# Biases carried by a constant feature and an altered weight matrix, instead of bias products

**Profiler page.** The page is one execution under the profiler, slowest core; times in us unless marked ns, Lnnn a source line. Parts: engine busy times, 40 slices in busy tenths (PEclk is TensorE's granted clock), DMA queues, the critical chain, the costliest instruction groups (busy, mean ns, idle before and its releaser), DMA issues.

```text
span 73.0 us, 1504 instructions; the slowest of 8 cores (72.4 to 73.0 us)
## 1 busy us (share of the span) xinstructions
PE 66.9 (92%) x430; PEld 55.6 (76%) x430; DVE 53.9 (74%) x197; ACT 53.1 (73%) x178; POOL 44.8 (61%) x95
## 2 busy tenths in 40 slices
PE   3997899999999999999999999998998999998910
PEld 2765799799999889988999887664567886896900
DVE  3578969988399410505677599999999999999650
ACT  3453645467999978999988894687758587988820
POOL 6585299995748702671633733533377599979950
PEclk9999999999999999999999999999999999999999
DMA  0669782000000000000000000000000000001232
GB/s 1 88 227 128 193 284 117 9 9 0 0 0 0 0 0 4 0 9 0 0 0 0 0 0 0 0 0 0 0 0 9 4 0 0 0 4 36 72 108 72
DMA packets 2624, 2.51 MB, mean 34 GB/s; under 512 B 428, under 2 KB 2360, under 8 KB 2616
## 3 DMA queue, kind: packets, MB, share of 16 engines
q1 hardware_dynamic: 2472, 2.35, 12.8%
q10 hardware_dynamic: 144, 0.07, 0.3%
HBM read 1.89 MB, written 0.52 MB: 33 GB/s over the span
## 4 chain that ended last, share of the span: by engine, by line
PE 54%; DVE 24%; DMA 7%; SPq 3%; POOL 3%; issue 3%; ACT 2%; POOLq 1%; DVEq 0%
PE bank L935 10%; PE bank L948 10%; DMA col<-in_cols 7%; PE bank L800 6%; PE bank L783 5%; DVE silu L1419 5%; DVE bank L1423 4%; SPq L296 3%; PE bank L896 3%; DVE silu L1437 3%; DVE h_y L1442 3%; PE bank L886 2%; PE bank L942 2%; POOL hq L432 2%; PE bank L965 2%
## 5 line engine op out<-in xcount | busy, mean ns | idle before, releaser
L391 POOL TENSOR_TENSOR rstd<-var_eps,minus_half 128x2 f32<-128x2 f32 x16 | 11.3, 709 | 17.0 <-ACT junk L509 14.8
L935 PE MATMUL bank<-x1T,w_ff 128*128 128x256 f32 x32 | 9.2, 385 | 0.0
L1038 PE MATMUL bank<-ones 128*128 128x256 bf16 x48 | 7.6, 326 | 1.2 <-DVE ones L1460 1.2
L948 PE MATMUL bank<-hidT,w_centred 128*128 128x256 f32 x32 | 8.4, 380 | 0.0
L427 POOL TENSOR_TENSOR h_y<-silu,h_inv 128x352 f32<-128x352 f32 x8 | 6.4, 797 | 2.9 <-DVE h_inv L1433 2.5
L1038 PEld LDWEIGHTS bank<-ones 128*128 128x128 bf16 x48 | 5.5, 117 | 2.6 <-DVE ones L1460 1.2
L571 ACT ACTIVATE hidT<-bank,col 128x256 f32<-128x256 f32 x16 | 7.1, 478 | 0.2
L992 PE MATMUL bank<-wgT,vT 128*128 128x352 f32 x16 | 6.3, 476 | 0.2
L1013 PE MATMUL bank<-wdT,hT 128*128 128x129 f32 (+1 forms) x48 | 6.3, 277 | 0.0
L935 PEld LDWEIGHTS bank<-x1T,w_ff 128*128 128x128 f32 x32 | 5.6, 190 | 0.9
L948 PEld LDWEIGHTS bank<-hidT,w_centred 128*128 128x128 f32 x32 | 5.6, 190 | 0.9 <-ACT hidT L571 0.2
(11 more groups left out here) (167 smaller groups left out, 190.9 us busy)
## 6 DMA issues: line engine op xcount, KB each, us to landing
w_rows<-in_w_fp SPq DMA_DIRECT2D x1, 560.0 KB, 7.2
w_ff<-in_w_ffn SPq DMA_DIRECT2D x1, 512.0 KB, 7.7
out_y<-y_out SPq DMA_DIRECT2D x8, 64.0 KB, 1.6
x_in<-in_x SPq DMA_DIRECT2D x3, 128.0 KB, 3.5
w_at<-in_w_attn SPq DMA_DIRECT2D x1, 192.0 KB, 3.7
x_in<-in_x ACTq DMA_DIRECT2D x1, 64.0 KB, 2.3
x_in<-in_x SPq DMA_DIRECT2D x1, 64.0 KB, 2.1
w_at<-in_w_attn SPq DMA_DIRECT2D x1, 64.0 KB, 6.9
```

Source lines behind the costliest of these rows:

```text
L391: pool.tensor_tensor(of_group(rstd[n], g), of_group(var_eps[n], g), minus_half[:, :], ALU.pow).then_inc(rstd_ready[n], 1)
L935: nc.tensor.matmul(hid_psum[g][c], w_ff[:, c * P:(c + 1) * P], x1T[g], start=True, stop=True).then_inc(hid_done[c], 1)
L948: last = nc.tensor.matmul(s_psum[g], w2[:, c * D:(c + 1) * D], hidT[g][c][:, :, :], start=False, stop=c == HC - 1)
L1038: nc.tensor.matmul(bank[b][:, 0:GN], ones3[:, 0:P], ones3[:, :], start=True, stop=True)
```

**Starting point.**

| quantity | before |
|---|---|
| time, median of 3 runs | 76.84 us (76.31 to 76.88) |
| profiled execution: time | 74.75 us |
| profiled execution: span of the slowest core | 73.0 us |
| busy: TensorE matmul | 66.9 us, 92%, 430 instructions |
| busy: VectorE | 53.9 us, 74%, 197 instructions |
| busy: ScalarE | 53.1 us, 73%, 178 instructions |
| busy: GpSimd | 44.8 us, 61%, 95 instructions |
| granted TensorE clock, every core | 1.000 |

**Task.**

```python
def _layernorm(x): return (x - mean(x)) / sqrt(var(x) + eps)          # no gain, no shift

def attention_block(x, Wq, bq, Wk, bk, Wv, bv, Wo, bo, W1, b1, W2, b2, g1, beta1, g2, beta2):
    x = x + linear_attention(x)     # Q = elu(x@Wq+bq)+1, K = elu(x@Wk+bk)+1, V = x@Wv+bv,
                                    # 16 heads of 8; (Q (K^T V)) / (Q sum(K) + eps) @ Wo + bo
    x = layer_norm(x, g1, beta1)
    return layer_norm(x + relu(x @ W1 + b1) @ W2 + b2, g2, beta2)

def fp4_block(x, w_gate, w_up, w_down):      # inputs and weights rounded to FP4 in blocks of 16
    return fp4_linear(silu(fp4_linear(x, w_gate)) * fp4_linear(x, w_up), w_down)

x = x + _layernorm(attention_block(_layernorm(x)))
x = x + _layernorm(fp4_block(_layernorm(x)))          # x is 16 x 512 x 128
```

**Change tried.** The 128 features of a normalised token sum to zero, so feature 127 is minus the sum of the others and carries nothing of its own. It is replaced by a one. In each of the three weight matrices row 127 is replaced by the bias, and the old row 127 is subtracted from rows 0 to 126: `last_rows` spreads it over a PSUM bank by two products, and VectorE adds that bank to the weights (`augment`). The bias products, the splitting of the biases and the picking matrices are gone. The residual is uT times a centred matrix that rebuilds feature 127 and brings in `bo` (`build_residual`, `place_bo`, `centre_residual`). The attention weights are loaded after the first tile and the last rows, ahead of group 1 of x. Ahead of the first turn of u stand 11 filler products in place of 20, behind it 26 in place of 28. The order of the steps, and the PSUM banks, are new on all engines. The diff, cut:

```diff
             load(x_in[0][:, 0, :], tile_of(x, 0), first_x_loaded[0])
-            load(bias_f[:, 0:D], bias_rows[:, :], bias_loaded)
+            load(last_row[:, :], w_last[:, :], last_row_loaded)
+            load(w_at[:, 0:3 * D], w_attn[:, 0:3 * D], w_attn_loaded)
             load(x_in[1], group_of(x, 1), x_loaded[1])
-            load(w_at[:, 0:3 * D], w_attn[:, 0:3 * D], w_attn_loaded)
             for g in range(2, GROUPS):
                 load(x_in[g], group_of(x, g), x_loaded[g])
             load(col[:, :], cols[:, :], cols_loaded)
...
+            def build_residual():
+                pool.affine_select(out=turned_residual[:, 0:D - 1], in_=ident[:, 0:D - 1], compare_op=ALU.not_equal,
+                                   fill=-1.0, base=-(P - 1), pattern=[[0, D - 1]],
+                                   channel_multiplier=1).then_inc(residual_turned, 1)
+                pool.tensor_scalar(residual[:, D:D + 1], ident[:, D - 1:D], EPS_FEATURE, None,
+                                   ALU.mult).then_inc(residual_eps, 1)
+
+            def place_bo():
+                pool.wait_ge(cols_loaded, 16)
+                pool.tensor_scalar(turned_residual[:, D - 1:D], bo_col, 1.0, None, ALU.mult).then_inc(residual_turned, 1)
...
-            act.wait_ge(picks_built, PARTS + 1)
-            nc.scalar.activation(picks[:, :, :], picks_col[:, :].unsqueeze(2).to_broadcast([P, len(BIASES), GN]),
-                                 ACT.Copy).then_inc(picks_ready, 1)
...
+            def copy_residual():
+                act.wait_ge(residual_done, 1)
+                copy(residual[:, 0:D], bank[RESIDUAL_BANK][:, 0:D]).then_inc(residual_ready, 1)
...
-            def biases_ready():
-                pe.wait_ge(picks_ready, 1)
-                pe.wait_ge(bias_parted, BIAS_STEPS)
-
-            def token_bias(psum, bias, start=True):
-                width = psum.shape[-1]
-                return nc.tensor.matmul(psum, picks[:, bias, 0:P],
-                                        bias_parts[:, 0:width].unsqueeze(1).to_broadcast([P, GT, width]),
-                                        start=start, stop=not start)
-
-            def tile_product(psum, t, rhs):
-                return nc.tensor.matmul(psum[:, t, :], uT[0][:, t, :], rhs, start=t == 0, stop=False)
...
+            def last_rows():
+                pe.wait_ge(last_consts, LAST_CONSTS)
+                pe.wait_ge(last_row_loaded, 16)
+                nc.tensor.matmul(bank[LAST_ROW_BANK][:, 0:3 * D], takes_last[:, :], last_row[:, :], start=True, stop=False)
+                nc.tensor.matmul(bank[LAST_ROW_BANK][:, 0:3 * D], picks_last[:, :], adds_one[:, :],
+                                 start=False, stop=True).then_inc(last_rows_done, 1)
+
+            def centre_residual():
+                pe.wait_ge(residual_turned, 2)
+                pe.wait_ge(centring_ready, 1)
+                nc.tensor.matmul(bank[RESIDUAL_BANK][:, 0:D], turned_residual[:, :], centring[:, :],
+                                 start=True, stop=True).then_inc(residual_done, 1)
...
+            def token_weights(psum, lhsT, rhs):
+                for t in range(GT):
+                    last = nc.tensor.matmul(psum[:, t, :], lhsT[:, t, :], rhs, start=True, stop=True)
+                return last
+
             def first_keys(t):
                 if t == 0:
-                    pe.wait_ge(w_attn_loaded, 16)
+                    pe.wait_ge(w_ready, 1)
                 pe.wait_ge(first_uT_ready, t + 1)
-                tile_product(k_psum[0], t, wk)
+                product = nc.tensor.matmul(k_psum[0][:, t, :], uT[0][:, t, :], wk, start=True, stop=True)
+                if t == GT - 1:
+                    product.then_inc(keys_done, 1)
 
             def first_values(t):
                 if t == 0:
-                    pe.wait_ge(w_attn_loaded, 16)
+                    pe.wait_ge(w_ready, 2)
                 pe.wait_ge(first_uT_ready, t + 1)
-                tile_product(v_psum[0], t, wv)
+                product = nc.tensor.matmul(v_psum[0][:, t, :], uT[0][:, t, :], wv, start=True, stop=True)
+                if t == GT - 1:
+                    product.then_inc(values_done, 1)
 
             def first_queries(g):
-                pe.wait_ge(w_attn_loaded, 16)
+                pe.wait_ge(w_ready, 3)
                 pe.wait_ge(first_uT_ready, GT)
-                nc.tensor.matmul(q_psum[0], wq, uT[0], start=True, stop=False)
-
-            def keys_bias(g):
-                biases_ready()
-                token_bias(k_psum[0], BIAS_K, False).then_inc(keys_done, 1)
-
-            def values_bias(g):
-                biases_ready()
-                token_bias(v_psum[0], BIAS_V, False).then_inc(values_done, 1)
-
-            def queries_bias(g):
-                biases_ready()
-                nc.tensor.matmul(q_psum[0], bias_parts[:, 0:D], picks[:, BIAS_Q, :],
-                                 start=False, stop=True).then_inc(queries_done, 1)
+                nc.tensor.matmul(q_psum[0], wq, uT[0], start=True, stop=True).then_inc(queries_done, 1)
...
             def first_turn(t):
+                if t == 0:
+                    pe.wait_ge(u_ones_ready, 1)
                 pe.wait_ge(first_u_ready, t + 1)
                 transpose(first_uT_psum[t], u[0][:, t, :]).then_inc(first_turned, 1)
 
@@ -864,18 +857,15 @@
 
             def keys(g):
                 pe.wait_ge(uT_ready, g)
-                token_bias(k_psum[g], BIAS_K)
-                token_product(k_psum[g], uT[g], wk, True).then_inc(keys_done, 1)
+                token_weights(k_psum[g], uT[g], wk).then_inc(keys_done, 1)
 
             def values(g):
                 pe.wait_ge(uT_ready, g)
-                token_bias(v_psum[g], BIAS_V)
-                token_product(v_psum[g], uT[g], wv, True).then_inc(values_done, 1)
+                token_weights(v_psum[g], uT[g], wv).then_inc(values_done, 1)
 
             def queries(g):
                 pe.wait_ge(uT_ready, g)
-                nc.tensor.matmul(q_psum[g], bias_parts[:, 0:D], picks[:, BIAS_Q, :], start=True, stop=False)
-                nc.tensor.matmul(q_psum[g], wq, uT[g], start=False, stop=True).then_inc(queries_done, 1)
+                nc.tensor.matmul(q_psum[g], wq, uT[g], start=True, stop=True).then_inc(queries_done, 1)
...
             def start_r(g):
                 if g == 0:
-                    biases_ready()
+                    pe.wait_ge(residual_ready, 1)
+                    pe.wait_ge(residual_eps, 1)
                     pe.wait_ge(first_uT_ready, GT)
                 else:
                     pe.wait_ge(uT_ready, g)
-                token_bias(r_psum[g], BIAS_O)
-                for t in range(GT):
-                    nc.tensor.matmul(r_psum[g][:, t, 0:D], uT[g][:, t, :], ident[:, :], is_transpose=True,
-                                     start=False, stop=False)
+                for t in range(GT):
+                    nc.tensor.matmul(r_psum[g][:, t, :], uT[g][:, t, :], residual[:, :], start=t == 0, stop=False)
...
             stay_busy(7, WARM_UP)
+            last_rows()
+            stay_busy(7, WARM_UP_REST)
             pe.wait_ge(consts_built, BUILT)
             first_turn(0)
-            stay_busy(1, 1)
             first_turn(1)
             first_keys(0)
             first_values(0)
+            first_values(1)
+            first_keys(1)
             first_queries(0)
-            first_values(1)
-            queries_bias(0)
-            first_keys(1)
-            values_bias(0)
-            keys_bias(0)
+            stay_busy(6, 1)
+            set_row_col()
             turn_u(1)
-            set_row_col()
+            centre_residual()
+            keys_values(0)
+            keys(1)
             start_r(0)
-            keys(1)
+            turn_u(2)
             queries(1)
             values(1)
-            turn_u(2)
...
             contract(2, 2)
             contract(2, 3)
+            turn_w(0)
             hidden(3, 1)
-            pe.wait_ge(var_ready[3], 2)
-            turn_w(0)
+            variance3(2)
+            start_s(3)
+            turn_s(2)
+            turn_w(1)
+            hidden(3, 0)
             turn_v(0)
-            variance3(2)
-            turn_w(1)
-            turn_s(2)
-            hidden(3, 0)
+            hidden(3, 3)
+            pe.wait_ge(hid_ready[1], 4)
+            hidden(3, 2)
             gate(0)
-            hidden(3, 3)
-            pe.wait_ge(var_ready[3], 3)
             up(0)
-            hidden(3, 2)
-            start_s(3)
+            gate(1)
             contract(3, 0)
             contract(3, 1)
             contract(3, 2)
-            gate(1)
             contract(3, 3)
             up(1)
...
-            def split_bias(i):
+            def augment(i):
...
-                    nc.vector.tensor_reduce(bias_sum[:, :], bias_f[:, 0:D], AX_X, ALU.add).then_inc(bias_parted, 1)
...
+                    dve.wait_ge(w_attn_loaded, 16)
+                    dve.wait_ge(last_rows_done, 1)
```

(252 more changed lines are left out.)

201 lines of the change are left out of this document (82 added, 119 removed).

**Effect.** Change in run time: +2.2%.

The changed kernel took 76.68 us (median of 20 runs, 76.02 to 77.52), the kernel before 75.22 us in its 20 runs beside it (74.67 to 76.88). Some executions of either kernel fall into a slower state, 3 of the 20 after and 8 of the 20 before, and the ratio leaves them out, which makes the medians 76.65 and 75.00 us. The ratio is 1.0222, with a 95% interval of 1.0191 to 1.0252: slower by 2.2%, about 1.65 us. The 76.84 us that the prediction started from is the median of three executions of 76.31 us or more; 12 of the 20 took 75.38 us or less.

What follows compares the result with a forecast made beforehand. TensorE was taken to bound the kernel from about 8.7 us, VectorE from 46.6 us. A start 0.14 us later, against some 0.4 us of closed waits and at most 0.2 us of fillers, gave about -0.3 us: 76.5 us, range 75.4 to 77.7.

Steps and rivals of the forecast that it cites:

- no change as the likeliest class: Whole kernel's time within 1% of before: chance 0.40, against 0.37 for faster and 0.23 for slower by over 1%.
- worst case: VectorE idle in the extra wait, all 0.86 us of later start paid, the stretch behind packed no better: 77.6 us.
- whatever is saved ahead of the landing of the columns is waited away again: TensorE's start: the column load, issued at 3.53 us and taking 5.12 us, stays seventh, so earlier savings gain nothing.
- TensorE's sum from that product to the second up product: TensorE's gapless stretch, about 8.7 to 46.5 us: 1.43 us saved, 0.92, 0.22 and 0.22 us added, gaining 0.07 us.
- The hand-over to VectorE: At 46.6 us VectorE's first gated product waits for the first up product: 0.86 - 0.65 - 0.07, or 0.14 us later.
- the hoped-for 0.4 us of closed waits: VectorE's packed stretch: of about 1 us of short waits, a new order may close some 0.4 us.
- the 0.2 us of later fillers: Two filler products fewer, saving 0.2 us at most.

**Why the prediction was wrong.**

It forecast 76.5 us from 76.84 us, a slight gain, with no change as the likeliest class; the kernel became 2.2% slower, by about 1.65 us. That 76.5 us lies so near the measured 76.68 us is luck: the 76.84 us was 1.6 us above the 75.22 us that the kernel before took beside the changed one, and the loss that the prediction did not foresee is of about that size. Its worst case added 0.8 us to the time before; the change added twice that.

**The main cause: TensorE works at 1.2 GHz for some 3 to 7 us longer at the start.** The change halves the fillers ahead from 20 to 10 and puts two products of one row behind them. In the kernel before, the eight cores rise to 2.4 GHz one by one between 4.5 and 6.0 us; after the change between 8.9 and 12.0 us, and every product in between takes twice its time: four passes of 128 columns 0.85 us, later 0.45 us. Two runs show it without any other part of the change. The old kernel with 10 fillers in place of 20 lost 3.0%, and with 10 fillers and the same two one-row products in the place of the others it lost 3.0% as well, though TensorE was busy nearly all that time. Two more show it in the new kernel. With the spreading left out and full-height products in its place the ratio fell from 1.022 to 1.012; with the spreading done by 128-row products and five fillers in the gaps it fell to 1.015. The second up product, from whose start both kernels need another 27.3 us, came 1.83 us later in the profile of the changed kernel; with the full-height start and no spreading, 1.34 us of that went.

**The failed step: that whatever is saved ahead of the landing of the columns is waited away again.** The prediction took the start of TensorE's long stretch without gaps, at the product that needs the small table of columns (`set_row_col`), as pinned at 8.7 us by the load of that table, and so gave what happens ahead of it no term. That was read from one core: there TensorE waited 0.24 us for the load; on the other seven the columns had landed up to 1.3 us before TensorE came to that product, and TensorE's own work set the start. At the low rate TensorE reached that product at 9.43 us on the mean, 0.76 us later than before, though its first keys started at the same time (6.55 and 6.60 us) and three bias products and a turn were gone from between; behind it, the cores that rose last were slow for another 2 us or more. The diff had the cut of the fillers in plain sight, and the prediction counted fillers only as work that may be saved.

**TensorE's sum from that product to the second up product: right in its kind, 0.6 us short.** The prediction had -1.43 us for thirteen bias products, +0.92 us for the residual as a real product, +0.22 us for centring its matrix, +0.22 us for a turn moved behind: -0.07 us. On a core that is at the full rate throughout this stretch in both kernels, it went from 36.62 us to 37.15 us, +0.53 us. By the starts in the timelines: bias products -1.43 us; residual 1.95 us in place of 0.87 us, +1.08 us; centring +0.22 us; the turn +0.25 us; and +0.41 us in the other groups together, in steps of up to 0.16 us either way, which no term held. What the changed order did in each of those small steps was not taken apart.

**A wait that the low rate hid.** The prediction gave VectorE's new order at the start no term. In the kernels with a full-height start VectorE has the normalised tokens of group 1 ready 1.1 to 1.7 us later than before (8.8 to 9.4 us against 7.7 us on the mean), and TensorE idles 0.15 to 0.42 us for tokens within this stretch on four or five of the eight cores, where the kernel before and the changed one do so on none. So a full-height start alone cannot win back the time of the kernel before: with the spreading left out TensorE began its stretch 0.36 us earlier than before and then needed 0.85 us more for it, from its own longer sum and from this wait together. No run changed VectorE's order by itself.

**The hand-over to VectorE: misread.** The prediction let VectorE's packed stretch hang on the first up product, and put the gated product behind it 0.86 us later, with 0.65 us less for VectorE to do from there. In the kernel before it is the second up product that ends the wait: it starts at 45.75 us and VectorE's next gated product at 46.61 us. Its place in the order did not change. From its start to the end of the core it is 27.3 us on the mean in both kernels. So the order on VectorE there cost nothing that can be measured, the hoped-for 0.4 us of closed waits did not come, and neither did the 0.2 us of later fillers, which stand behind that product in both kernels.

**What is settled and what is not.** That the low rate is the largest part is shown. Its share of the measured 2.2% is less sharp: 1.34 of 1.83 us in one profiled execution, 1.0 of 2.2% in the times, whose intervals leave room on both sides; and the kernel that shows it also leaves the spreading itself out. With the spreading kept the residue was 1.5%. How the residue divides between TensorE's longer sum and the wait for VectorE stays open.

**What to carry to other kernels.**

Fillers at the start are not slack: before cutting them or putting other work in their place, look at what one pass takes later and whether the new work fills the array as they did. On eight cores the time is set by the one that rises last, so mending six of them does not show in it: look at every core. A wait read from the slowest core need not exist on the others, and a slower engine can hide one that appears when it is mended. Read TensorE's rate from the durations of equal products; and in a stretch without a gap, sum the new and old groups by their starts, since small steps between groups can outweigh what was saved.

**What was not expected of the hardware.**

- Products of one row did nothing for the clock that could be seen: 2 us of them were worth what idling was (77.01 and 77.03 us).
- A core that was at 2.4 GHz at 4.9 us fell back to 1.2 GHz at about 7.9 us (granted clock 0.50 from 8 to 11 us), with two waits of 0.65 and 0.68 us in between, while six others, in the same execution, rose between 4.9 and 6.2 us and stayed up. The cause of the fall was not isolated.
- In one execution of the kernel with 20 fillers ahead of the spreading, the span is 73.5 us on one core and 77.0 us on another, with the same instructions on both; what differs is when the clock rose (about 4.1 and 13.7 us).
- The granted clock of the profile reads 1.00 ahead of its first change, though TensorE starts at 1.2 GHz: four passes of 128 columns take 0.85 us under it and 0.45 us later.
